# A decoder of two layers on one core: two VectorE operations by reduction, first loads ahead of the barrier, new order tables

**Profile.** How to read it: one execution, slowest core, us unless ns; L and a number is a source line. 1 busy time by engine, 2 the same in 40 slices (tenths; PEclk the granted TensorE clock), 3 DMA queues, 4 the chain that set the end, 5 groups by cost and what they waited for, 6 DMA issues and landing times. The chain is left out here.

```text
span 1322.5 us, 26566 instructions
## 1 busy us (share of the span) xinstructions
PE 1206.9 (91%) x9658; PEld 913.9 (69%) x9658; DVE 1029.0 (78%) x2261; ACT 733.2 (55%) x2577; POOL 458.2 (35%) x581
## 2 busy tenths in 40 slices
...
## 3 DMA queue, kind: packets, MB, share of 16 engines
...
## 5 line engine op out<-in xcount | busy, mean ns | idle before, releaser
L729 PE MATMUL ps<-wmoe,m_wx 128*128 128x384 f32 x1024 | 343.3, 491 | 0.1
L729 PEld LDWEIGHTS ps<-wmoe,m_wx 128*128 128x128 f32 x1024 | 192.0, 191 | 130.2 <-issue 4.7
L1228 DVE STREAM_TRANSPOSE probsT<-a_probs 32x512 f32<-32x512 f32 (+1 forms) x340 | 227.8, 670 | 5.5 <-ACT a_probs L976 0.8
L1142 POOL TENSOR_TENSOR m_wx<-m_wbc,m_xT 128x512 f32<-128x512 f32 x128 | 161.8, 1269 | 191.1 <-PE ps L729 126.5
L976 ACT ACTIVATE a_probs<-a_probs,a_nmax 128x128 f32<-128x128 f32 x512 | 197.5, 389 | 28.7 <-DVE a_nmax L1213 28.3
L1164 POOL TENSOR_TENSOR f_gu<-f_gu 128x384 f32<-128x384 f32 x96 | 94.2, 995 | 107.1 <-ACT f_gu L1060 107.0
L1228 DVE STREAM_TRANSPOSE probsT<-b_probs 32x512 f32<-32x512 f32 (+1 forms) x170 | 114.0, 670 | 11.0 <-ACT b_probs L976 8.6
L757 PE MATMUL ps<-wmo,m_wbc 128*128 128x256 f32 x512 | 118.9, 383 | 0.0
L1207 DVE TENSOR_TENSOR a_probs<-ps,mask 128x512 f32<-128x512 f32 x128 | 82.9, 681 | 32.5 <-PE ps L611 31.7
L757 PEld LDWEIGHTS ps<-wmo,m_wbc 128*128 128x128 f32 x512 | 95.2, 190 | 15.6 <-issue 1.9
L885 PE MATMUL ps<-f_xT,wgu 128*128 128x128 f32 (+1 forms) x768 | 100.8, 282 | 1.3 <-DVE f_gu L1423 1.3
...
## 6 DMA issues: line engine op xcount, KB each, us to landing
...
```

Of the source, the lines that this page charges most:

```text
L729: mm = nc.tensor.matmul(b[:, 0:3 * H0], M.wx[:, n % RING, j * P:(j + 1) * P], wmoe[:, c, G * g + j, :], start=(n == 0 and j == 0), stop=(n ...
L1142: nc.gpsimd.tensor_tensor(M.wx[:, n % RING, :].rearrange("p (j t) -> p j t", j=G), M.wbc[:, g, :].rearrange("p (j t) -> p j t", j=G), M.xT ...
L1228: v = nc.vector.transpose(probsT[cols, banks, :].rearrange("p g (h q) -> p (g h) q", q=P)[:, :, rows], S.probs[rows, banks, :].rearrange(" ...
```

**Timings so far.**

- time, median of 3 runs: 1324.87 us (1324.11 to 1325.23)
- profiled execution, its own time: 1324.25 us
- profiled execution, span: 1322.5 us
- TensorE (PE) busy: 1206.9 us (91%)
- VectorE (DVE) busy: 1029.0 us (78%)
- ScalarE (ACT) busy: 733.2 us (55%)
- GpSimd (POOL) busy: 458.2 us (35%)
- mean granted TensorE clock: 0.968 of full speed

**Task.**

```python
x = _layernorm(x + _L0_attn_ref(x, L0_attn_w_qkv, L0_attn_b_qkv, L0_attn_w_out, L0_attn_b_out), axis=-1)
x = _layernorm(x + _L0_xattn_ref(x, ctx_2048, ctx_2048), axis=-1)
x = _layernorm(x + _L0_ffn_ref(x, ...), axis=-1)      # attention over 16 gated experts' projections
x = _layernorm(x + _L1_attn_ref(x, L1_attn_Wq, L1_attn_Wk, L1_attn_Wv, L1_attn_Wo), axis=-1)
x = _layernorm(x + _L1_xattn_ref(x, ctx_2048, ctx_2048, mask_BxS2_ff1, ...), axis=-1)   # linear attention
x = _layernorm(x + _L1_ffn_ref(x, ...), axis=-1)      # gated FFN, low-rank experts, top 2 of 8
```

```python
attn = jax.nn.softmax(scores, axis=-1)                         # 16 heads of 16: one inverse sum per head
d_delta = h @ Ad_e.T @ Bd_e.T * SCALING                        # for each of the two chosen experts,
acc + d_delta * we[:, None]                                    # weighted and summed
```

**Modification.**

- The spread of the inverse sums (each of 16 values to 16 columns, in both softmax stages A and B) is a reduction over an axis of one element and no longer a copy.
- In the FFN the product of the down-projected ranks with the mask is written back to PSUM, and a reduction over the two halves replaces the addition of two SBUF halves.
- In the first block SyncE loads only the first weights and the first x; the six constants are loaded from ScalarE's queue; context, residual x, output weights and their bias follow in the main block.
- The tables of all engines are new, in the same form.

```diff
 HEAD_PE = """
-A0 q@4 | A0 k@0 | A0 v@6 | A0 sc0@7241 | A0 rT@5 | A0 pv0@6 | A0 pj@1 | A0 xT@3 | A0 sc1@4731 | A0 pv1@2 | A0 oT@3
+A0 q@6 | A0 v@1 | A0 k@5 | A0 sc0@3075 | A0 rT@7 | A0 pv0@1 | A0 pj@7 | A0 xT@6 | A0 sc1@4325 | A0 pv1@7 | A0 oT@1
...
 HEAD_DVE = """
-A0 xt | A0 ct | A0 mk0.0 | A0 mk0.1 | A0 mk0.2 | A0 mk0.3 | A0 va | A0 mx0.0 | A0 mx0.1 | A0 mx0.2 | A0 mx0.3 | A1 xt
+A0 xt | A0 va | A0 mk0.0 | A0 mx0.0 | A0 mk0.1 | A0 ct | A0 mx0.1 | A0 mk0.2 | A0 mx0.2 | A0 mk0.3 | A0 mx0.3 | A1 xt
...
 ORDER_POOL = """
-M6 wa.0 | M6 wa.1 | M6 wa.2 | M6 wa.3 | B7 n4 | C6 vm | M6 n | A5 n1 | M5 rn | F7 h.0 | A4 vc | F7 h.1 | F7 h.2
-F7 h.3 | F7 h.4 | M5 wx.0 | M5 wx.1 | M5 wx.2 | M5 wx.3 | A4 xb | F7 h.5 | M5 wx.4 | M5 wx.5 | M5 wx.6 | M5 wx.7
-B6 n3 | B6 xb | A4 n0 | F7 n
+A5 n1 | M5 rn | A4 vc | F7 h.0 | F7 h.1 | F7 h.2 | F7 h.3 | F7 h.4 | F7 h.5 | M5 wx.0 | M5 wx.1 | M5 wx.2 | M5 wx.3
+M5 wx.4 | M5 wx.5 | M5 wx.6 | M5 wx.7 | A4 xb | B6 n3 | B6 xb | A4 n0 | F7 n | M5 wa.0 | M5 wa.1 | M5 wa.2 | M5 wa.3
+C5 vm | B6 n4 | M5 n
 """
...
         with nc.Block() as pre:
             @pre.sync
             def _(sp):
-                def load(dst, src, s):
-                    sp.dma_start(dst, src).then_inc(s, 16)
-
-                load(cst[:, :], const, w_c)
-                load(simn[:, :, :], sim.rearrange("(c p) e -> p c e", p=P), w_c)
-                load(sig[:, :], gates, w_c)
-                load(bqk0[:, :], b_qk0, w_c)
-                load(mask[:, :], causal, w_c)
-                load(bv0, b_v0, w_c)
+                sp.dma_start(wqkv0[:, :, :], w_qkv0.rearrange("(c p) n -> p c n", p=P)).then_inc(w_a0, 16)
                 for b in range(G):
-                    load(blocks(A.xq, b), quadrants(x, 0)[b, :, :, :, :], A.xq_ld)
-                load(wqkv0[:, :, :], w_qkv0.rearrange("(c p) n -> p c n", p=P), w_a0)
-                for b in range(G):
-                    load(blocks(A.cq, b), quadrants(ctx_in, 0)[b, :, :, :, :], A.cq_ld)
-                load(A.xin[:, :], seq(x, 0), A.x_ld)
-                load(A.cx[:, :], seq(ctx_in, 0), A.c_ld)
-                load(wo0[:, :, :], w_o0.rearrange("(c p) n -> p c n", p=P), w_o)
-                load(bo0[:, :], b_o0, w_o)
+                    sp.dma_start(blocks(A.xq, b), quadrants(x, 0)[b, :, :, :, :]).then_inc(A.xq_ld, 16)
...
             @pre.scalar
             def _(act):
+                def load(dst, src):
+                    act.dma_start(dst, src).then_inc(w_c, 16)
+
+                load(cst[:, :], const)
+                load(bqk0[:, :], b_qk0)
+                load(simn[:, :, :], sim.rearrange("(c p) e -> p c e", p=P))
+                load(sig[:, :], gates)
+                load(mask[:, :], causal)
+                load(bv0, b_v0)
                 act.wait_ge(w_c, 16 * 6)
...
+                def first_loads():
+                    for b in range(G):
+                        load(blocks(A.cq, b), quadrants(ctx_in, 0)[b, :, :, :, :], A.cq_ld)
+                    load(A.xin[:, :], seq(x, 0), A.x_ld)
+                    load(wo0[:, :, :], w_o0.rearrange("(c p) n -> p c n", p=P), w_o)
+                    load(bo0[:, :], b_o0, w_o)
+                    load(A.cx[:, :], seq(ctx_in, 0), A.c_ld)
...
+                first_loads()
                 for stage, turn, step, part in periods(HEAD_SP, ORDER_SP, TAIL_SP):
...
                 def sums_spread(S, k):
                     dve.wait_ge(S.prob, nth(S.prob, G * (k + 1)))
                     then(nc.vector.reciprocal(S.rsum[:, :], S.rsum[:, :]))
-                    nc.vector.tensor_copy(heads(S.rep[:, :]), S.rsum[:, :].unsqueeze(2).broadcast_to([P, NH, HD])).then_inc(S.rep_sb, 1)
+                    nc.vector.tensor_reduce(heads(S.rep[:, :]), S.rsum[:, :].unsqueeze(2).broadcast_to([P, NH, HD]).unsqueeze(3), AX.X, ALU.max).then_inc(S.rep_sb, 1)
...
                 def f_down_ranks():
                     dve.wait_ge(F.ha_ps, nth(F.ha_ps, 1))
-                    then(nc.vector.tensor_tensor(F.zz, bank("F d.0", 0)[:, 0:2 * P].rearrange("p (s t) -> p s t", s=2), F.zz, ALU.mult))
-                    nc.vector.tensor_tensor(F.zz[:, 0, :], F.zz[:, 0, :], F.zz[:, 1, :], ALU.add).then_inc(F.zz_sb, 1)
+                    ha = bank("F d.0", 0)[:, 0:2 * P]
+                    then(nc.vector.tensor_tensor(ha, ha, F.zz.rearrange("p s t -> p (s t)"), ALU.mult))
+                    nc.vector.tensor_reduce(F.zz[:, 0, :], ha.rearrange("p (s t) -> p t s", s=2), AX.X, ALU.add).then_inc(F.zz_sb, 1)
```

More of the change, by code:

```diff
@@ L48 @@
-M1 wb@1267 | A2 sc0@0152 | M1 e.0@6 | M1 e.1 | M1 e.2 | M1 e.3 | M1 e.4 | B0 rT@0 | B0 pv@5 | M1 e.5 | M1 e.6
-B0 pj@4 | A2 rT@1 | M1 e.7 | A2 pv0@3 | B0 xT4@5 | M1 qkT@4 | A2 pj@0 | B0 q4@6 | M1 s@7 | B0 fq@1524 | M1 pT@3
+A0 q@6 | A0 v@1 | A0 k@5 | A0 sc0@3075 | A0 rT@7 | A0 pv0@1 | A0 pj@7 | A0 xT@6 | A0 sc1@4325 | A0 pv1@7 | A0 oT@1
+A1 q@4 | A1 v@3 | M0 xT@7 | M0 lg@2 | A1 k@5 | M0 wT@2 | M0 wb@0257 | A1 sc0@0461 | M0 e.0@7 | M0 e.1 | M0 e.2
+M0 e.3 | M0 e.4 | A1 pv0@5 | A1 rT@6 | M0 e.5 | A1 pj@6 | M0 e.6 | M0 e.7 | M0 qkT@3 | A1 xT@2 | M0 s@7 | M0 pT@4
@@ L50 @@
+M0 ao@4 | C0 k@6 | A1 sc1@2351 | M0 o.0@7 | M0 o.1 | M0 o.2 | M0 o.3 | C0 v@4 | C0 fk@4706 | C0 kv@5 | B0 xT@1
+B0 q@0 | A1 pv1@2 | B0 v@6 | A1 oT@3 | A2 v@5 | A2 q@7 | B0 k@2 | M1 xT@0 | M1 lg@5 | B0 sc@4206 | A2 k@3 | M1 wT@1
+M1 wb@4137 | A2 sc0@2064 | M1 e.0@1 | M1 e.1 | M1 e.2 | B0 rT@4 | M1 e.3 | M1 e.4 | B0 pv@0 | M1 e.5 | B0 pj@4
+M1 e.6 | M1 e.7 | A2 rT@6 | A2 pv0@0 | B0 xT4@2 | M1 qkT@3 | A2 pj@4 | B0 q4@1 | M1 s@6 | B0 fq@2735
 """
 ORDER_PE = """
-A5 xT@7 | B7 nd@10 | M6 ao@5 | C6 k@6 | A5 sc1@2734 | C6 v@5 | M6 o.0@2 | M6 o.1 | B7 pj4@7 | M6 o.2 | C6 fk@7631
@@ L53 @@
[L53 to L57, removed]
@@ L58 @@
-B6 fq@4612 | M5 pT@3
+M6 pT@0 | A5 xT@7 | B7 nd@23 | M6 ao@6 | C6 k@1 | A5 sc1@4075 | C6 v@6 | M6 o.0@4 | M6 o.1 | B7 pj4@0 | C6 fk@1532
+M6 o.2 | M6 o.3 | F7 xT@2 | C6 kv@0 | F7 r@36 | F7 b.0@1 | B6 xT@4 | F7 b.1@0 | F7 b.2@3 | B6 q@2 | F7 b.3@1
+A5 pv1@0 | B6 v@4 | A5 oT@5 | F7 rT@0 | A4 q@7 | B6 k@2 | A4 v@3 | F7 l.0@0 | F7 l.1@2 | F7 l.2@7 | B6 sc@4056
+M5 xT@7 | F7 l.3@2 | M5 lg@4 | A4 k@0 | F7 b.4@7 | F7 b.5@3 | F7 d.0@04 | F7 d.1 | F7 l.4@5 | F7 d.2 | M5 wT@7
+F7 l.5@2 | M5 wb@1735 | F7 d.3 | F7 d.4 | F7 d.5 | A4 sc0@2671 | M5 e.0@0 | M5 e.1 | M5 e.2 | M5 e.3 | M5 e.4
@@ L59 @@
+B6 rT@3 | B6 pv@6 | M5 e.5 | M5 e.6 | A4 rT@7 | B6 pj@6 | M5 e.7 | A4 pv0@2 | B6 xT4@3 | M5 qkT@0 | A4 pj@2 | B6 q4@3
+M5 s@5 | F7 z | B6 fq@3716
 """
 TAIL_PE = """
[L61 to L64, removed]
@@ L90 @@
[L90 to L93, removed]
+C11 k@2 | M11 pT@3 | A12 xT@7 | M11 ao@3 | B10 nd@01 | A12 sc1@4576 | C11 v@3 | M11 o.0@0 | M11 o.1 | B10 pj4@5
@@ new lines @@
+M11 o.2 | M11 o.3 | F10 xT@6 | F10 b.0@5 | F10 r@40 | F10 b.1@6 | F10 b.2@3 | C11 fk@5627 | B11 xT@1 | B11 q@7
+B11 v@6 | A12 pv1@3 | B11 k@1 | A12 oT@5 | A13 v@7 | F10 rT@1 | C11 kv@4 | F10 l.0@0 | F10 l.1@2 | F10 l.2@3
+M12 xT@1 | B11 sc@6045 | A13 q@7 | M12 lg@2 | F10 d.0@06 | F10 b.3@4 | A13 k@1 | F10 l.3@2 | F10 d.1 | F10 d.2
+F10 b.4@3 | M12 wT@7 | F10 l.4@2 | F10 b.5@3 | F10 l.5@4 | M12 wb@5327 | F10 d.3 | F10 d.4 | F10 d.5 | A13 sc0@4712
+M12 e.0@0 | F10 z | M12 e.1 | M12 e.2 | B11 rT@3 | M12 e.3 | M12 e.4 | B11 pv@1 | M12 e.5 | M12 e.6 | M12 e.7
@@ new lines @@
+B11 pj@1 | M12 qkT@2 | A13 rT@0 | M12 s@1 | A13 pv0@3 | M12 pT@1 | B11 xT4@7 | B11 q4@4 | A13 pj@1 | B11 fq@2653
+B11 nd@50 | M12 ao@6 | A13 xT@4 | C12 k@2 | A13 sc1@3617 | C12 v@4 | B11 pj4@0 | M12 o.0@5 | M12 o.1 | M12 o.2
+M12 o.3 | F11 xT@4 | C12 fk@0372 | F11 b.0@4 | F11 b.1@1 | F11 r@56 | C12 kv@1 | F11 b.2@3 | A13 pv1@4 | B12 xT@3
+A13 oT@7 | A14 v@5 | A14 q@4 | F11 rT@3 | B12 q@2 | B12 v@0 | B12 k@7 | F11 l.0@3 | F11 l.1@4 | F11 l.2@5
+B12 sc@2173 | F11 l.3@6 | M13 xT@5 | F11 b.3@1 | M13 lg@4 | F11 b.4@5 | A14 k@2 | F11 d.0@04 | F11 d.1 | F11 d.2
@@ new lines @@
+M13 wT@3 | F11 b.5@7 | M13 wb@5263 | F11 l.4@1 | F11 l.5@7 | F11 d.3 | A14 sc0@1256 | M13 e.0@7 | M13 e.1 | M13 e.2
+M13 e.3 | M13 e.4 | B12 rT@3 | B12 pv@5 | M13 e.5 | M13 e.6 | B12 pj@1 | M13 e.7 | F11 d.4 | F11 d.5 | A14 rT@5
+B12 xT4@1 | A14 pv0@2 | B12 q4@3 | A14 pj@0 | M13 qkT@5 | B12 fq@6137 | M13 s@2 | F11 z | M13 pT@7 | A14 xT@2
+M13 ao@5 | B12 nd@14 | A14 sc1@7056 | M13 o.0@2 | M13 o.1 | B12 pj4@4 | M13 o.2 | M13 o.3 | C13 k@1 | F12 xT@5
+C13 v@6 | F12 r@74 | C13 fk@0672 | F12 b.0@3 | B13 xT@2 | F12 b.1@1 | F12 b.2@3 | B13 q@7 | C13 kv@1 | A14 pv1@0
@@ new lines @@
+B13 v@5 | A14 oT@2 | B13 k@3 | F12 rT@5 | A15 v@0 | A15 q@5 | F12 l.0@2 | F12 l.1@7 | F12 l.2@6 | M14 xT@5
+B13 sc@3427 | F12 b.3@6 | M14 lg@5 | F12 l.3@1 | F12 l.4@5 | F12 d.0@34 | F12 b.4@0 | F12 d.1 | M14 wT@2 | A15 k@6
+F12 b.5@7 | F12 d.2 | F12 l.5@2 | M14 wb@0176 | F12 d.3 | F12 d.4 | F12 d.5 | A15 sc0@0572 | M14 e.0@3 | M14 e.1
+M14 e.2 | F12 z | M14 e.3 | M14 e.4 | B13 rT@7 | B13 pv@1 | M14 e.5 | B13 pj@5 | M14 e.6 | M14 e.7 | A15 rT@4
+B13 xT4@1 | M14 qkT@7 | A15 pv0@3 | B13 q4@1 | A15 pj@4 | B13 fq@7351 | M14 s@0 | B13 nd@62 | A15 xT@5 | M14 pT@7
@@ new lines @@
```

(90 more changed lines are left out.)

132 lines of the change are left out of this document (28 added, 104 removed).

**Estimate beforehand.** TensorE was taken to set the pace from 150 us to the tail, and loads to set the end of the first block. 1324.9 - 4.5 (start) - 1 (spreads) = 1319.4 us; predicted 1319 us, between 1310 and 1326.

**Effect.** Slower: a run takes 1.3% more time than it did.

The changed kernel takes 1341.58 us (median of 4 runs, 1338.29 to 1343.66) beside 1324.53 us for the kernel before in the same comparison: a ratio of 1.0126, with a 95% interval of 1.0104 to 1.0148. It is 17 us slower. The profiled execution took 1342.40 us, with a span of 1340.6 us.

What follows compares the result with a forecast made beforehand.

Steps and rivals of the forecast that it cites:

- I give the reordered tables nothing in the middle, and plus or minus 6 us: Middle of the kernel: the new engine orders were put at zero net change, with 6 us of uncertainty either way.
- The strongest way to the other side: Middle periods: a new order costs TensorE 0.8 us in each of ten, 8 us, ending near 1327.5 us.
- The bound I drew from the window: From 600 to 900 us: TensorE busy 294.76 of 300.00 us, so better order could gain at most about 5 us.
- The start: First block: loads split over SyncE and ScalarE end it 4.9 or 3.7 us earlier; about -4.5 us at the end.
- reaches the end nearly whole: First sequence: a chain without slack, so the earlier end of the first block shortens the total by about 4.5 us.
- The spreads: Softmax spreads as reductions: win about 0.4 us where slow, lose 0.15 us where fast; about -1 us on the path.

**Why the prediction was wrong.**

The forecast was 1319 us, between 1310 and 1326, with 0.70 for faster. The kernel became 17 us slower, 1341.58 us.

**The step that failed: "I give the reordered tables nothing in the middle, and plus or minus 6 us".** No reason stood behind that nothing. The new tables cost 1.6 us in each period, 14.7 us over the nine periods from sequence 2 to sequence 11 (74.94 to 76.58 us each). The main cause is one small load. The new order of SyncE's queue puts the token mask behind the store and ten other loads, and GpSimd's new order puts the inverse deviation of a layer norm, which VectorE needs at once, behind the product with that mask. In one period GpSimd idled 3.96 us for the mask, VectorE 2.02 us for GpSimd, TensorE 1.34 us for VectorE. With the mask load alone moved ahead the changed kernel took 1328.36 us; with GpSimd's two steps alone swapped back, and the mask still late, it took 1329.88 us. Either gives back about 12 to 13 of the 17 us, so it takes both: the late load, and the urgent step queued behind its user. With SyncE's new order alone in the old kernel the period stayed at 74.86 us.

**The strongest way to the other side was named, and mis-sized.** I had a new order that costs TensorE 0.8 us in each of ten periods, 1327.5 us. The loss was of that kind, but 1.6 us in each period, and I had named no wait that would cause it. The bound I drew from the window, at most 5 us per 300 us to be had since TensorE was busy 294.76 of 300, holds for gains only. It does not bound what a new order can lose, and I gave no reason for a range symmetric about zero.

**The start: right, with its size off.** Instead of 4.5 us the first transposition came 2.8 us earlier. I assumed that the constants land as before. ScalarE issued them until 4.00 us, and the last one landed after 4.1 us and not 2.1, beside 768 KB of weights and the loads of x. With the old tables and all of the new code, 3.3 us of lead stood when the last sequence left stage M, but only 0.6 us reached the time (median 1324.26 beside 1324.88 us): in the last 85 us the granted clock averaged 0.81 for 0.88. One of its ten runs had the mean clock of the kernel before, 0.967, and took 1321.03 us, beside 1324.88 to 1325.88. So the early start "reaches the end nearly whole" as long as the clock in the tail is the same. There TensorE idles, and its granted clock goes to and fro between 2.4 and 1.2 GHz (1.00 and 0.50 in stretches of 5 us). Why it is lower in most runs of the new code is not shown.

**The spreads: the waiting was rightly read, the worth was not.** I gave the reductions 1 us. In the old order they gave nothing: the spread fell from a median of 872 to 420 ns and the period stayed at 74.96 us. In the new order they are worth about 1.0 us per period: with the copies back (and the old loads) the new tables took 77.61 us per period and 1354.51 us. There the copy began just behind a GpSimd product and lasted a median of 1283 ns, and TensorE waited 1.2 us more per period for the transpositions behind it.

**What stays open.** With the mask in time the period is 75.36 us, 0.4 us above the old one, and the time 1.0016 of before (1.0002 to 1.0029). Over the nine periods TensorE then idles 12.5 us for 12.0 before, and is busy 665.7 us for 662.6 with as many matmuls (5429 and 5430 in the trace). So by the trace most of the rest is longer matmul time in the new order and not waiting; which matmuls, I did not isolate. The last 86 us of the changed kernel are 4.7 us longer than before, at a granted clock of 0.79 for 0.88. That is not the order of its tail: with GpSimd's two steps swapped back the same tail took 80.5 us at 0.88. What sets the clock there is open.
